# A reordered tail of a chunked delta-rule slot: joins of the inverse, the sum of squares and the masking in other places

## The edit

Nothing is computed differently; instructions move within the slot. (1) VectorE sums the squares of y in chunk 5 instead of 4. (2) VectorE transposes TTc in chunk 6 ahead of the taps and the state update, not behind y. (3) In chunk 6 TensorE now runs x32, the transposes of y and y32; VectorE's copies of y32 come ahead of chunk 7. (4) In chunk 7, x64 and t64 come ahead of the projection, and VectorE's t64 copies ahead of tap 2. (5) GpSimd masks G ahead of the inverse root and the normalization of y. (6) ScalarE exponentiates half of G in chunk 6 and half in chunk 7.

```diff
-                  6: (["yt0", "yt1"] if scan else []) + (["x32"] if follow else []),
-                  7: (["y32"] if follow else []) + (["o0", "o1"] if scan else [])
-                  + (["x64a", "x64b", "t64a", "t64b"] if follow else [])}.get(c, [])
+                  6: (["x32"] if follow else []) + (["yt0", "yt1"] if scan else []) + (["y32"] if follow else []),
+                  7: (["x64a", "x64b", "t64a", "t64b"] if follow else []) + (["o0", "o1"] if scan else [])}.get(c, [])
...
-            if scan:
-                pool.wait_ge(guessed, first_guess + 1)
-                inverse_root(t.rstd[:, :], t.var[:, :], t.spare[:, 0, :])
-                normalize(0, t.rstd[:, :])
             if conv:
                 pool.wait_ge(rows_in, 16)
                 for half in range(2):
                     g = units(t.G[:, 4 * half:4 * half + 4, :, :])
                     pool.tensor_tensor(g, g, mid(t.far[:, :], 4 * R), ALU.add).then_inc(masked, 1)
+            if scan:
+                pool.wait_ge(guessed, first_guess + 1)
+                inverse_root(t.rstd[:, :], t.var[:, :], t.spare[:, 0, :])
+                normalize(0, t.rstd[:, :])
...
+                if follow and c == 7:
+                    lo, hi = slice(0, 64), slice(64, 128)
+                    pe.wait_ge(y_moved, 1)
+                    for i, name in enumerate(("x64a", "x64b")):
+                        out = take(name)
...
-                if scan and c == 6:
-                    pe.wait_ge(y_normed, first + 1)
-                    for i in range(2):
-                        turn_y(f"yt{i}", 0, i)
                 if follow and c == 6:
                     out = take("x32")
                     pe.wait_ge(turned, 1)
...
-                if follow and c == 7:
+                if scan and c == 6:
+                    pe.wait_ge(y_normed, first + 1)
+                    for i in range(2):
+                        turn_y(f"yt{i}", 0, i)
+                if follow and c == 6:
                     out = take("y32")
                     moved(pe, "x32")
...
-                if scan and c == 7:
-                    moved(pe, "yt0")
-                    moved(pe, "yt1")
-                    for i in range(KT):
-                        project(f"o{i}", i)
                 if follow and c == 7:
-                    lo, hi = slice(0, 64), slice(64, 128)
-                    pe.wait_ge(y_moved, 1)
-                    for i, name in enumerate(("x64a", "x64b")):
-                        out = take(name)
...
                     moved(pe, "y32")
                     for i, name in enumerate(("t64a", "t64b")):
                         out = take(name)
...
+                if scan and c == 7:
+                    moved(pe, "yt0")
+                    moved(pe, "yt1")
+                    for i in range(KT):
+                        project(f"o{i}", i)
...
-                if conv and c == 7:
+                if conv and c >= 6:
                     act.wait_ge(ngc_ready, 1)
-                    act.wait_ge(masked, 2)
...
+                    act.wait_ge(masked, c - 5)
+                    for u in range(U // 2 * (c - 6), U // 2 * (c - 5)):
+                        g = units(t.G[:, :, :, :])[:, u, :]
+                        act.activation(g, g, ACT.Exp, bias=t.ngc[:, u // R, u % R:u % R + 1])
...
+                if follow and c == 6:
+                    dve.wait_ge(back_in, 16 * 2 * NB32)
+                    for q, at_col in ((0, 0), (1, S32), (2, 0)):
+                        rows = slice(q * S32, (q + 1) * S32)
+                        ins = dve.transpose(t.Tc[rows, :, at_col:at_col + S32], t.TTc[rows, :, :])
+                    ins.then_inc(turned, 1)
                 if conv and c % 2:
                     tap(c // 2, 1)
...
-                if scan and c == 4:
+                if scan and c == 5:
                     rms(first + 1, t.var[:, :])
                     dve.wait_ge(var_ready, first + 1)
                     guess(t.rstd[:, :], t.var[:, :]).then_inc(guessed, 1)
                 if follow and c == 6:
-                    dve.wait_ge(back_in, 16 * 2 * NB32)
-                    for q, at_col in ((0, 0), (1, S32), (2, 0)):
-                        rows = slice(q * S32, (q + 1) * S32)
-                        ins = dve.transpose(t.Tc[rows, :, at_col:at_col + S32], t.TTc[rows, :, :])
-                    ins.then_inc(turned, 1)
-                if follow and c == 7:
                     dve.wait_ge(spare_ready, at["y32"] + 1)
                     grid = spare("y32").rearrange("p (u i) -> p u i", i=S32)
                     dve.tensor_copy(t.Tc[32:64, :, 0:S32], grid[32:64]).then_inc(y_moved, 1)
                     dve.tensor_copy(TT(o)[0:32, :, 32:64], grid[0:32])
                     dve.tensor_copy(TT(o)[64:96, :, 96:128], grid[64:96]).then_inc(given("y32"), 1)
+                if follow and c == 7:
+                    for i, name in enumerate(("t64a", "t64b")):
+                        dve.wait_ge(spare_ready, at[name] + 1)
+                        dve.tensor_copy(TT(o)[0:64, 8 * i:8 * i + 8, 64:128],
+                                        spare(name)[0:64, :].rearrange("p (u i) -> p u i", i=64)).then_inc(given(name), 1)
                 if conv and c == 7:
                     tap(3, 2)
...
```

More of the change, by code:

```diff
@@ L1166, in _ @@
                                       start=r == 0, stop=False)
+                if follow and c == 7:
[3 more added lines that the diff above has]
+                        out = take(name)
+                        for u in range(8):
+                            mm = pe.matmul(out[hi, u * 64:(u + 1) * 64], units(t.E[:, :, :, :])[lo, 8 * i + u, hi],
+                                           t.Tc[lo, 8 * i + u, :], start=True, stop=True)
+                        mm.then_inc(spare_ready, 1)
                 if follow and c == 0:
@@ L1331, in _ @@
                     square_y(first, 0)
[L1332 to L1335, removed]
                 if follow and c == 6:
@@ L1342, in _ @@
                     ins.then_inc(given("x32"), 1)
-                if conv and c == 7:
-                    act.wait_ge(ngc_ready, 1)
-                    act.wait_ge(masked, 2)
[L1346 to L1356, removed]
+                if scan and c == 6:
+                    act.wait_ge(y_summed, first + 1)
+                    for i in range(2):
+                        move_yT(f"yt{i}", i)
+                if follow and c == 7:
+                    for i, name in enumerate(("x64a", "x64b")):
+                        act.wait_ge(spare_ready, at[name] + 1)
+                        act.activation(t.X64[64:128, 8 * i:8 * i + 8, :],
+                                       spare(name)[64:128, :].rearrange("p (u i) -> p u i", i=64),
+                                       ACT.Copy).then_inc(given(name), 1)
+                if conv and c >= 6:
+                    act.wait_ge(ngc_ready, 1)
+                    act.wait_ge(masked, c - 5)
+                    for u in range(U // 2 * (c - 6), U // 2 * (c - 5)):
+                        g = units(t.G[:, :, :, :])[:, u, :]
+                        act.activation(g, g, ACT.Exp, bias=t.ngc[:, u // R, u % R:u % R + 1])
         @block.vector
@@ L1504, in _ @@
                     tap(3, 3)
[L1505 to L1509, removed]
 def delta(nc, k, banks, x, a):
```

## The program it belongs to

```python
attn = -(jnp.einsum('BHJLA,BHJMA->BHJLM', kbj, kj) * decay)      # strictly lower triangular
attn = jax.lax.fori_loop(1, chunk_size, correction_step, attn) + eye   # inverse of a unit triangle
v_corr = jnp.einsum('BHJLM,BHJMU->BHJLU', attn, vbj)
k_cd = jnp.einsum('BHJLM,BHJMA->BHJLA', attn, kbj * jnp.exp(gj)[..., None])
...
def chunk_step(st, j):
    v_new = vc - jnp.einsum('BHLA,BHAU->BHLU', kcd, st)
    inter = jnp.exp(gc)[..., None] * jnp.einsum('BHLA,BHAU->BHLU', qc, st)
    out_c = inter + jnp.einsum('BHLM,BHMU->BHLU', intra, v_new)
    st = st * jnp.exp(gc[:, :, -1])[..., None, None] + jnp.einsum('BHMA,BHMU->BHAU', k_dec, v_new)
...
xg = x * jax.nn.silu(zf)
normed = norm_w * (xg * jax.lax.rsqrt((xg * xg).mean(-1, keepdims=True) + EPS))
return normed.reshape(Bs, Tl, VALUE_DIM) @ W_out
```

## Baseline

| one slot of the loop, start to start about 84 us | start, us | what |
|---|---|---|
| chunk 5 of the scan | 1991.85 | keys times state; its inverse product starts at 1996.46 |
| the solved blocks are sent out | 1997.11 | d_G masked by GpSimd from 2002.28 for 4.67 us |
| transposes of TTc | 2009.20 | behind the state update and y of chunk 6 |
| x32, then chunk 7 | 2011.61 | chunk 7 runs 2013.93 to 2019.87 on TensorE |
| y32, projection, x64, t64 | 2019.80 | TensorE done at 2030.12 |
| last instruction of the slot | 2031.33 | TensorE starts the next slot at 2032.40 |

### Its profile

How to read it: one execution, slowest core, us unless ns; L and a number is a source line. 1 busy time by engine, 2 the same in 40 slices (tenths; PEclk the granted TensorE clock), 3 DMA queues, 4 the chain that set the end, 5 groups by cost and what they waited for, 6 DMA issues and landing times. The chain is left out here.

```text
span 3724.7 us, 52734 instructions
## 1 busy us (share of the span) xinstructions
PE 2984.3 (80%) x18654; PEld 2088.3 (56%) x18654; DVE 1945.2 (52%) x3978; ACT 1345.6 (36%) x2601; POOL 1404.2 (38%) x3211
## 2 busy tenths in 40 slices
PE   6778565688888888888888888888888888887687
PEld 3444442566666666666666666666666666666333
DVE  5454543455555555555555555555555555553323
ACT  4332322333333344434443333433433334433211
POOL 0110212444444444444444444544454444443100
PEclk8778776799999999999999999999999999998889
DMA  1110002222232232322332233222233222221000
GB/s 42 40 30 10 24 14 37 51 46 57 47 59 48 58 53 46 52 46 51 50 61 46 53 53 52 46 52 49 57 51 60 48 50 52 46 52 35 1 24 23
DMA packets 377392, 164.50 MB, mean 44 GB/s; under 512 B 278016, under 2 KB 360832, under 8 KB 376704
## 3 DMA queue, kind: packets, MB, share of 16 engines
q1 hardware_dynamic: 377216, 161.80, 23.4%
HBM read 134.75 MB, written 19.66 MB: 41 GB/s over the span
## 5 line engine op out<-in xcount | busy, mean ns | idle before, releaser
L1088 PE MATMUL psum<-x,d_w 128*128 128x512 f32 x1024 | 507.2, 626 | 112.9 <-DVE d_cv L1367 51.8
L1285 ACT ACTIVATE d_Und<-psum,d_sc 128x128 f32<-128x128 f32 x512 | 159.9, 363 | 799.8 <-PE psum L1159 799.5
L1052 POOL TENSOR_TENSOR d_prod<-d_inv,d_blk 128x126 f32<-128x126 f32 (+22 forms) x992 | 349.5, 352 | 119.0 <-DMA d_blk<-blocks 43.7
L1056 POOL TENSOR_TENSOR d_inv<-d_inv,d_prod 128x126 f32<-128x126 f32 (+22 forms) x992 | 364.2, 367 | 77.8
L1097 PE MATMUL psum<-d_wz,x 128*128 128x256 f32 x1024 | 306.9, 428 | 90.6 <-PEq L66 90.6
L1088 PEld LDWEIGHTS psum<-x,d_w 128*128 128x128 f32 x1024 | 187.8, 198 | 294.3 <-issue 164.8
L1432 DVE SCALAR_TENSOR_TENSOR d_S<-d_S,d_mine,psum 128x128 f32<-128x128 f32 x384 | 116.1, 344 | 397.1 <-PE psum L1175 397.1
L1159 PE MATMUL psum<-d_rest,d_TT 128*128 128x128 f32 x896 | 180.1, 331 | 175.3 <-DVE d_rest L1416 172.3
L997 POOL COPY d_taps<-d_taps_all 128x16 f32 (+1 forms) x32 | 6.3, 196 | 785.8 <-issue 394.2
L1159 PEld LDWEIGHTS psum<-d_rest,d_TT 128*128 128x128 f32 x896 | 139.3, 219 | 272.9 <-DVE d_rest L1416 258.4
L1274 ACT ACTIVATE d_z<-psum 128x256 f32<-128x256 f32 x256 | 97.8, 382 | 504.2 <-PE psum L1097 504.2
(11 more groups left out here) (290 smaller groups left out, 6182.7 us busy)
## 6 DMA issues: line engine op xcount, KB each, us to landing
d_G<-rows SPq DMA_DIRECT2D x32, 1024.0 KB, 13.8
d_qe<-rows SPq DMA_DIRECT2D x32, 1024.0 KB, 12.3
d_blk<-blocks SPq DMA_DIRECT2D x64, 256.0 KB, 3.8
d_w<-in_w_heads SPq DMA_DIRECT2D x17, 512.0 KB, 3.5
d_inv<-seed SPq DMA_DIRECT2D x32, 256.0 KB, 12.5
blocks<-d_E SPq DMA_DIRECT2D x128, 64.0 KB, 2.1
solved<-d_inv SPq DMA_DIRECT2D x64, 128.0 KB, 2.9
d_TTc<-solved SPq DMA_DIRECT2D x128, 64.0 KB, 2.3
```

The lines of the kernel that those rows point to most:

```text
L1052: pool.tensor_tensor(prod, T[:, 0:m, j:j + 1].to_broadcast([P, m, w]), mid(A[:, j, j + 1:], m), ALU.mult).then_inc(solve_step, 1)
L1056: pool.tensor_tensor(T[:, 0:m, j + 1:], T[:, 0:m, j + 1:], prod, ALU.add).then_inc(solve_step, 1)
L1088: mm = pe.matmul(wide[:, j * W:(j + 1) * W], t.w[:, kt, w * P:(w + 1) * P], x[:, kt, b * L + j * W:b * L + (j + 1) * W], start=kt == 0, st ...
L1285: ins = act.activation(t.Und[:, p, r * P:(r + 1) * P], banks[3][:, r * P:(r + 1) * P], ACT.Copy, scale=sc(b)[:, 2, c, r:r + 1])
```

## Expected

The later of two chains, the scan or the solved blocks' return through HBM, bounds each slot. 1.1 us more over 31 slots, +34 us, plus 5 for half clock gave 3775 us, 8 in 10 between 3690 and 3845.

## On the chip

The kernel now needs 6.6% more time.

The change made the kernel slower: 3977.64 us (median of 4 runs, 3970.15 to 3999.57) against 3735.64 us (a fourth run of the kernel before is in this median). The ratio is 1.066, 95% interval [1.064, 1.069], or +242 us; over 31 slots that is 7.8 us each. From the page after: the span, TensorE's row and the clock row.

A forecast was written before the change was run, and what follows sets the result against it.

The forecast's parts named there:

- chunk 7 may be slow again in some slots: Chunk 7 of the scan: TensorE idles in chunk 6, then runs small matmuls, perhaps at half clock; +5 us likeliest, up to +35.
- The forecast of the serial order: Joins to slot's end: y32's copies delay chunk 7, last add and tap follow the projection; 1.1 us longer per slot, +34 us.
- They don't reach the end: Scan, chunk 5: 4 to 5 us saved there mostly become waiting for the solved blocks; joins start only 0.9 us earlier.
- The strongest way to the other side: Slot's barrier: dense projection before it keeps the clock up; 1.6 us net gained per slot, about 3687 us; faster overall 0.31.

## Afterwards

### Why the prediction was wrong

The direction was right, the size was not: 3775 us forecast, at most 3845, and 3977.6 measured. Point by point:

- **Main cause.** TensorE runs most of the tail of each slot at half clock (1.2 GHz): 21.7 of 29.7 us, against 4.9 of 19.4 before. A slot is one turn of the delta rule's loop, and its tail here is the part from the end of VectorE's transposes of TTc, the solved 32x32 blocks, to its end. In it TensorE joins these blocks to 64 rows (x32, y32) and to 128 rows (x64, t64), runs the scan's last chunk (chunk 7) and the output projection. The change puts small products (x32 and y32, 32x32), the transposes of y, a wait, chunk 7 and small products again (x64 and t64, 64x64) ahead of the 128x512 projection. The granted clock falls about where y32 starts and returns only in the projection; in all 31 slots x64 and t64 run at half clock throughout. Identical products then cost 180 us more busy time in the trace (y32 31.6, x64 50.4, t64 50.4, projection 47.5), of a loss of 242 us. Two runs show it. With the projection put back ahead of x64 and t64 the kernel took 3825 us, 153 less, and 142 us of that are x64 and t64 at their old speed and the projection near it. With all orders left as changed and five idle dense products per slot added (two ahead of y32, three in chunk 7), it took 3812 us, 165 less, although 169 us of busy time came in and y32 started 3.0 us later. A low clock that were a mere bystander could not be cured by extra work.
- **The failed step: "chunk 7 may be slow again in some slots: up to +35 us, +5 at the likeliest".** The forecast saw the low clock and confined it to chunk 7, which had run at half clock before already. It priced y32, x64, t64 and the projection at full clock, as they had run before. The term was mis-sized: +5 against +180 us, because the price at half clock was never worked out for the very products that were moved. Their full speed had come from their places. In the kernel before, y32 stood behind chunk 7, and in 30 of 31 slots the clock was back by the time the projection started; y32 itself was partly at half clock in 18. x64 and t64 stood behind the projection, and in every kernel that was run with that order they were at full clock in all 31 slots, even where the projection had started at half.
- **The forecast of the serial order, +1.1 us per slot, +34 us,** put y32's copies ahead of chunk 7 and the last add and tap behind the projection. It is 0.9 us saved ahead of the joins and 2.0 us more from there to the slot's end. No run shows it alone. Of the 10.3 us by which this last part grew, the low clock explains up to 8.4 (an estimate: half of the 16.8 us more at half clock), which leaves at least 1.9. With the five idle products the kernel is 78 us, 2.5 us per slot, above the one before, but that holds the later start of y32 on one side and a clock that is low for only 2.6 us of the tail, 4.9 in the kernel before, on the other. The forecast also finished chunk 7 before x64, while the code puts x64 between chunk 7's inverse product and its state product: y of chunk 7 came at 85.5 us of the slot against 76.8 before.
- **"They don't reach the end", of the 4 to 5 us that moving the sum of squares takes off the scan: right.** The squares alone moved in the kernel before gave a ratio of 1.005 [1.001, 1.008]; the squares with the early transposes 1.002 [0.999, 1.005]. VectorE's idle time for the solved blocks, ahead of the transposes, rose from 25.2 us in two waits to 133.7 us in 32. The transposes ahead of the joins could start 1.6 us earlier (median), forecast 0.9. That even this was lost goes with the clock: with the squares alone moved, TensorE spent 11.6 us of each tail at half clock instead of 4.9. That this is the reason is read from the trace and was not tested.
- **"The strongest way to the other side", the dense projection right before the barrier keeping the clock up into the next slot: it did not.** The forecast gave it as a rival that would save 1.6 us a slot. TensorE idles 4.20 us at one such barrier after (2.28 before), and the first 20 us of a slot hold 4.9 us of half clock after, 4.1 before (means).
- **Masking first** was not in the forecast. In the old order of the joins it costs: with squares and early transposes alone 3739.9 us, with the masking also first 3810.3 us, 70 more. There x32 stands behind the transposes of y, which wait for the normalized y, and it started at 69.0 us of the slot instead of 66.4. In the changed order x32 stands ahead of them; what masking first costs there was not tried.

The Trainium skill, "TensorE: Matmul & The Clock Gate", section "What's actually happening", says that the clock has two states, 1.2 and 2.4 GHz, set by how busy TensorE has been recently. The trace agrees on the two levels (0.50 and 1.00 of 2.4 GHz in its windows), but "busy" there is not the busy time of a profile: in one slot after the change TensorE was busy for 10.00 of 10.00 us by its records, all of it at half clock, first with 64x64 and 128-row products and then with the projection, in which the clock came back. The ends of pipelined products are modelled in these records, so full busy time does not say that TensorE was at its peak.

### What to carry to other kernels

When products are moved on TensorE, price them at both clock levels: take a row of the same product at half clock and one at full, and look in the trace where the clock falls and what ran before it returned. Here it was no gain to draw the 32x32 and 64x64 products together and leave the 128x512 ones to the end; with the projection between them again, 153 of 242 us were back. And a stall removed ahead of a fixed arrival, here the blocks coming back from HBM, only became another wait; with that stall alone removed the kernel was no faster (ratio 1.005) and its clock was low for longer.

### What the runs showed of the hardware

- Extra dense work can pay for itself: 5 products of 128x512 per slot, 169 us busy in all, took 165 us off the changed kernel. 13 of them, 423 us busy, restored the clock as well but made it 104 us slower.
- At half clock the 64x64 products took 313 ns each by the records instead of 222, and 3.67 us instead of 2.05 for 32 in a row.
- The masking by GpSimd held up one of VectorE's smallest instructions, the first guess of the inverse root over eight columns. Timeline after, end of chunk 5:

```profile
2015.41 4.65 POOL L1061 TENSOR_TENSOR d_G<-d_G,d_far 128x1024 f32<-128x1024 f32 x2 [1.38 <-DMA d_G<-rows]
2016.02 1.21 DVE L1389 TENSOR_REDUCE d_ss<-d_yq 128x8 f32<-128x1024 f32 x1
...
2017.26 0.54 DVE L1391 TENSOR_SCALAR d_var<-d_ss 128x8 f32<-128x8 f32 x1
...
2017.83 2.26 DVE L1384 TENSOR_SCALAR d_rstd<-d_var 128x8 int32<-128x8 int32 x1
2020.01 0.60 DVE L1414 SCALAR_TENSOR_TENSOR d_rest<-psum,d_mine,d_V 128x128 f32<-128x128 f32 x2
```

The guess takes 2.26 us here, 2.00 in the mean, against 0.18 before; it ends at 2020.09, when GpSimd's second pass ends (2020.06), while the reduction beside the first pass took its usual 1.21. In the kernel with squares and transposes moved but the masking in its old place the guess took 0.17 us; with the masking first as well, 2.00. The Trainium skill, "SBUF — State Buffer", section "SBUF: two separate sides", has a rule that fits: GpSimd and some forms of VectorE instruction lock a shared port pair for a whole instruction, and the other fully blocks. That the guess is of such a form no run here shows. The delay holds back chunk 6's subtraction right behind it (d_rest, 2020.01), but not the transposes of TTc: ahead of them VectorE waits 2.92 us more for the solved blocks.
